# Two causal attentions in one long kernel: PSUM banks by consumer, exponentials of one bank, another order of the work, other stacks and another queue for the row maxima

## What was changed

Of the eight PSUM banks, two slots of two banks (0 to 3) now serve the maxima and the small operations, banks 4, 5 and 6 the exponentials, one bank at a time in turn, and bank 7 the outputs. An exponential covers one bank, so there are twice as many. The planner keeps clocks of TensorE, VectorE and ScalarE and of every slot and bank, and orders maxima, exponentials, products with the values and the small operations by them. The weights and biases of queries and keys are permuted so that the projections come out by dimension and not by head; with that a store of all products that use one part is one transfer with a repeated source (6 in place of 12 for half a batch), and the scratch has the product outermost. All four stacks of the first half are read before the second half is stored. The transfers of the maxima are issued from GpSimd's queue instead of SyncE's, where they had stood behind stores and stacks of six groups.

```diff
-Q_PARTS = (0, 0, 1, 1, 0, 2)
-K_PARTS = (0, 1, 0, 1, 2, 0)
+Q_PARTS = (0, 1, 0, 1, 0, 2)
+K_PARTS = (1, 1, 2, 0, 0, 0)
...
-SLOTS, O_BANKS = 3, (6, 7)
+SLOTS, E_BANKS, O_BANKS = 2, (4, 5, 6), (7,)
 RING = 6
...
             act.wait_ge(g.wqkv_loaded, 16)
-            act.mul(g.b_wqkv[:, 0:P], g.b_wqkv[:, 0:P], SCALE).then_inc(kern_kept, 1)
+            by_dim = lambda a: a.rearrange("p (h d) -> p d h", d=HD)
+            split = lambda a: a.rearrange("p (d h) -> p d h", h=H)
+            act.mul(split(g.b_wqk[:, 0, :]), by_dim(g.b_wqkv[:, 0:P]), SCALE).then_inc(kern_kept, 1)
+            act.copy(split(g.b_wqk[:, 1, :]), by_dim(g.b_wqkv[:, P:2 * P])).then_inc(kern_kept, 1)
             act.wait_ge(kern_turned, 1)
-            act.mul(g.c_wqkv[:, 0:P], ps[:, 0, 0:P], SCALE).then_inc(kern_kept, 1)
-            act.copy(g.c_wqkv[:, P:3 * P], ps[:, 0, P:3 * P]).then_inc(kern_kept, 1)
+            act.mul(split(g.c_wqk[:, 0, :]), by_dim(ps[:, 0, 0:P]), SCALE).then_inc(kern_kept, 1)
+            act.copy(split(g.c_wqk[:, 1, :]), by_dim(ps[:, 0, P:2 * P])).then_inc(kern_kept, 1)
+            act.copy(g.c_wv[:, :], ps[:, 0, 2 * P:3 * P]).then_inc(kern_kept, 1)
             act.copy(g.c_wo[:, :], ps[:, 0, 3 * P:4 * P]).then_inc(kern_kept, 1)
 
...
+        njob, nout, nstep = 0, 0, 0
+        pe_at, pe_tiled, dve_at, act_at = 0, True, 0, 0
+        slot_at, bank_at = [0] * SLOTS, [0] * len(E_BANKS)
+        turned_at, chunk_end, unit_end, kept_at = {}, {}, {}, 0
+        nslot, ndone = 0, 0
+        pvs, late, exp_end = [], [], []
+        TURN_NS, LATENCY, SWITCH = 7500, 260, 110
+        while units or steps or pvs or late:
+            options = []
             if units:
+                gi = chunks[units[0][1]][0]
+                ready = max(slot_at[nslot % SLOTS], dve_at if units[0][0] == "turn" else 0)
+                if gi < RING or gi - RING in chunk_end:
+                    if gi >= RING:
+                        ready = max(ready, chunk_end[gi - RING] + 5000)
+                    options.append((ready, dve_at - 300, "max"))
             if late:
+                ready = max(slot_at[nslot % SLOTS], late[0][0])
+                options.append((ready, dve_at - 200 if len(units) > 12 else dve_at - 400, "late"))
+            if steps and steps[0][1] in turned_at and nstep - ndone < PTS - 1:
+                free = [bank_at[(2 * nstep + j) % len(E_BANKS)] for j in range(2)]
+                options.append((max(turned_at[steps[0][1]], *free), act_at, "exp"))
+            if pvs:
+                waiting = nstep - ndone
+                options.append((max(pvs[0][0], kept_at if pvs[0][1][4] else 0),
+                                pe_at + 900 if waiting < 3 else pe_at - 500 if waiting >= PTS - 2 else pe_at + 300, "pv"))
+            start = max(pe_at, min(o[0] for o in options))
+            _, _, what = min((o for o in options if o[0] <= start + 30), key=lambda o: o[1])
...
+                    pe_at += 20 + n / 2.4 + (120 if u[4] == u[3] // 4 else 0)
+                dve_at = max(dve_at, pe_at + LATENCY) + max_cost(u)
+                slot_at[nslot % SLOTS] = dve_at + 80
...
+                for j in range(2):
+                    act_at = max(act_at, pe_at + LATENCY) + 175 + 0.83 * each
+                    bank_at[(2 * nstep + j) % len(E_BANKS)] = act_at + 80
...
         bank_of = lambda slot: 2 * (slot % SLOTS)
+        step_banks = lambda n: [E_BANKS[(2 * n + j) % len(E_BANKS)] for j in range(2)]
...
                 b, half = divmod(hx, 2)
                 for r in range(3):
                     for w, which in ((0, Q_PARTS), (1, K_PARTS)):
+                        rows = [c for c in range(NPROD) if which[c] == r]
+                        step = rows[1] - rows[0] if len(rows) > 1 else 1
                         sp.wait_ge(part[r], 2 * hx + w + 1)
-                        for c in range(NPROD):
-                            if which[c] == r:
-                                sp.dma_start(scratch[b, w, :, HD * c:HD * c + HD, cols(half)],
-                                             parts[b][:, 2 * half + w, r, :]).then_inc(stored[hx], 16)
+                        sp.dma_start(scratch[b, w].rearrange("c p s -> p c s")[:, rows[0]:rows[-1] + 1:step, cols(half)],
+                                     parts[b][:, 2 * half + w, r:r + 1, :].to_broadcast([P, len(rows), BANK])).then_inc(stored[hx], 16)
 
             def stack(gi, half):
                 b, gr = gi // NG, order[gi % NG]
                 r = gi % RING
-                sp.wait_ge(stored[2 * b + half], 16 * 2 * NPROD)
+                sp.wait_ge(stored[2 * b + half], 16 * 6)
                 for w, dst in ((0, qs), (1, ks)):
-                    src = scratch[b, w].rearrange("(g h o) c s -> g o c h s", h=2, o=2)[gr]
+                    src = scratch[b, w].rearrange("c (d g h o) s -> g o (c d) h s", g=NG, h=2, o=2)[gr]
                     for odd in range(2):
                         sp.dma_start(dst[rows_of(odd, NPROD * HD), r, :, cols(half)], src[odd][:, :, cols(half)]).then_inc(stacked[half][r], 16)
 
             store(0)
-            stack(0, 0)
+            for gi in range(NG):
+                stack(gi, 0)
             store(1)
-            for gi in range(1, NG):
-                stack(gi, 0)
             for gi in range(NG):
                 stack(gi, 1)
             store(2)
             store(3)
-            for gi in range(NG, RING):
+            for gi in range(NG, 2 * NG):
+                if gi >= RING:
+                    sp.wait_ge(scored, 2 * last_step[gi - RING] + 2)
                 stack(gi, 0)
                 stack(gi, 1)
-            for k, (gi, b, gr, c) in enumerate(chunks):
-                if 2 * NG < k <= 2 * NG + 2 * NG - RING:
-                    later = RING + k - 2 * NG - 1
-                    sp.wait_ge(scored, last_step[later - RING] + 1)
-                    stack(later, 0)
-                    stack(later, 1)
-                sp.wait_ge(max_step, 3 * k + 3)
-                if k:
-                    sp.wait_ge(max_stacked, 32 * k)
-                sp.dma_start(scratch_max[k].rearrange("r p q -> p r q"), np3[:, k % 2, :, :]).then_inc(max_stored, 16)
-                sp.wait_ge(max_stored, 16 * k + 16)
-                by_head = scratch_max[k].rearrange("r (h o i) q -> o r h (i q)", o=2, i=4)
-                for odd in range(2):
-                    at = HALF * odd + ROW_MAX
-                    sp.dma_start(qs[at:at + 3, gi % RING, :, cols(c)], by_head[odd]).then_inc(max_stacked, 16)
-            sp.wait_ge(max_stacked, 32 * len(chunks))
 
         @block.gpsimd
         def _(pool):
@@ -965,6 +993,18 @@
             for i in range(4):
                 xs = g.x[:, 4 * i:4 * i + 4, :]
                 pool.tensor_tensor(xs, xs, g.bcast[:, bc_o:bc_o + 1, :].to_broadcast([P, 4, P]), ALU.add).then_inc(bias_added, 1)
+
+            for k, (gi, b, gr, c) in enumerate(chunks):
+                pool.wait_ge(max_step, 3 * k + 3)
+                if k:
+                    pool.wait_ge(max_stacked, 32 * k)
+                pool.dma_start(scratch_max[k].rearrange("r p q -> p r q"), np3[:, k % 2, :, :]).then_inc(max_stored, 16)
+                pool.wait_ge(max_stored, 16 * k + 16)
+                by_head = scratch_max[k].rearrange("r (h o i) q -> o r h (i q)", o=2, i=4)
+                for odd in range(2):
+                    at = HALF * odd + ROW_MAX
+                    pool.dma_start(qs[at:at + 3, gi % RING, :, cols(c)], by_head[odd]).then_inc(max_stacked, 16)
+            pool.wait_ge(max_stacked, 32 * len(chunks))
...
-            def score(slot, n, st):
+            def score(n, st):
                 k = st[1]
                 gi, b, gr, c = chunks[k]
-                r, bank = gi % RING, bank_of(slot)
+                r, banks = gi % RING, step_banks(n)
+                if 2 * n + 1 >= len(E_BANKS):
+                    pe.wait_ge(exped, 2 * n + 2 - len(E_BANKS))
                 stack_ready(k)
                 pe.wait_ge(max_stacked, 32 * k + 32)
...
-                        last = mm(ps[:, bank + odd, off:BANK], ks[rows, r, pair, P * kb:P * kb + P], qs[rows, r, pair, q0:BANK * c + BANK],
-                                  not diag, True, skip_group_check=True)
-                last.then_inc(scored, 1)
+                        mm(ps[:, banks[odd], off:BANK], ks[rows, r, pair, P * kb:P * kb + P], qs[rows, r, pair, q0:BANK * c + BANK],
+                           not diag, True, skip_group_check=True).then_inc(scored, 1)
 
             def mix(job, st, nout, first, n):
-                pe.wait_ge(exped, n + 1)
+                pe.wait_ge(exped, 2 * n + 2)
...
                 elif kind == "s":
                     n, st = rest
-                    act.wait_ge(scored, n + 1)
+                    banks = step_banks(n)
                     if n >= PTS:
                         act.wait_ge(pv_done, job_of[n - PTS] + 1)
-                    bank = bank_of(slot)
                     if st[0] == "win":
```

(126 more changed lines are left out.)

56 lines of the change are left out of this document (21 added, 35 removed).

## What the kernel has to compute

```python
qkv = x @ w_qkv + b_qkv
q, k, v = (heads(t) for t in jnp.split(qkv, 3, axis=-1))       # B, H, S, 8
def _attend(q, k, v, mask):
    scores = jnp.einsum('bhqd,bhkd->bhqk', q, k) * HEAD_DIM ** (-0.5)
    scores = jnp.where(mask[None, None], -jnp.inf, scores)
    w = jax.nn.softmax(scores, axis=-1)
    return jnp.einsum('bhqk,bhkd->bqhd', w, v)
global_mask = diff < 0                                          # diff = i - j
local_mask = (diff < 0) | (diff > WINDOW)                       # WINDOW = 32
out = ctx @ w_out + b_out
```

## The kernel as it stood

| | |
|---|---|
| median of 3 runs | 1316.1 us (1313.82 to 1318.08) |
| the profiled execution's own time | 1312.86 us |
| its span | 1311.1 us |
| busy: TensorE, VectorE, ScalarE, GpSimd | 1049.0, 767.5, 594.8, 81.7 us |
| granted TensorE clock, mean | 0.907 of full speed |
| windowed attention | about 150 to 385 us |
| full attention | about 720 to 1076 us |
| first reduction to maxima, windowed and full | 181.3 and 751.4 us |
| first transfer of maxima into the query stack, windowed and full | 217.8 and 789.6 us |
| one exponential, 128x256 and 128x1024 | 378 and 1043 ns |
| one copy of an output bank, 128x512 | 580 ns |

### Its profile

One profiled execution on the slowest core, in us unless ns is written; L12 is line 12 of the kernel. 1 busy time (PEld: TensorE's weight loads), 2 busy tenths in 40 slices (PEclk: granted clock), 3 DMA queues, 4 the chain that ended last, 5 costly groups with the idle time before them and its releaser, 6 DMA issues. The chain is left out here.

```text
span 1311.1 us, 24712 instructions
## 1 busy us (share of the span) xinstructions
PE 1049.0 (80%) x9225; PEld 741.8 (57%) x9225; DVE 767.5 (59%) x2444; ACT 594.8 (45%) x910; POOL 81.7 (6%) x117
## 2 busy tenths in 40 slices
PE   3898752878879568999998626788887879999997
PEld 1576531535457457999997302232232338999996
DVE  7884441767643656655555335777777646555653
ACT  2554341534645334454542504455654655445541
POOL 3334300000000100000000100000000000000000
PEclk9898895989989887999999858798898998999998
DMA  4104064010022200000000470000000000000001
GB/s 102 17 1 133 25 187 128 5 37 20 5 61 73 65 0 1 1 1 1 1 1 1 129 198 14 2 2 3 26 26 3 4 3 1 1 1 1 1 1 33
DMA packets 51819, 43.22 MB, mean 33 GB/s; under 512 B 6795, under 2 KB 49144, under 8 KB 51704
## 3 DMA queue, kind: packets, MB, share of 16 engines
q1 hardware_dynamic: 51704, 41.65, 11.8%
HBM read 26.18 MB, written 14.02 MB: 31 GB/s over the span
## 5 line engine op out<-in xcount | busy, mean ns | idle before, releaser
L1672 DVE SCALAR_TENSOR_TENSOR r_z<-ps,r_comb,r_z 128x128 f32<-128x128 f32 x512 | 159.4, 342 | 169.6 <-issue 136.4
L1447 PEld LDWEIGHTS ps<-e_w,r_ht 128*128 128x128 f32 x2048 | 247.7, 191 | 10.8
L1447 PE MATMUL ps<-e_w,r_ht 128*128 128x128 f32 x2048 | 248.4, 275 | 0.0
L1232 DVE TENSOR_REDUCE cb_mx<-ps 128x2 f32<-128x1024 f32 (+1 forms) x192 | 175.2, 951 | 80.8 <-PE ps L971 79.7
L1447 PE MATMUL ps<-r_xs,e_w 128*128 128x512 f32 x768 | 212.4, 413 | 0.0
L1530 ACT ACTIVATE r_ht<-ps 128x1024 f32<-128x1024 f32 x128 | 129.7, 1023 | 178.5 <-PE ps L1447 176.5
L1447 PEld LDWEIGHTS ps<-r_xs,e_w 128*128 128x128 f32 x768 | 137.7, 193 | 23.5
L971 PE MATMUL ps<-qs,ks 64*128 64x128 bf16 (+4 forms) x840 | 100.3, 288 | 12.6 <-DVE cb_mx L1232 8.7
L971 PE MATMUL ps<-ks,qs 61*128 61x512 bf16 (+4 forms) x672 | 100.8, 327 | 9.4 <-DVE cb_mx L1232 4.9
L1215 ACT ACTIVATE xn<-ps 128x1024 f32<-128x1024 f32 (+3 forms) x80 | 65.2, 819 | 53.4 <-PE ps L971 52.8
L1215 ACT ACTIVATE cb_pt<-ps 128x1024 f32<-128x1024 f32 (+3 forms) x64 | 52.2, 819 | 79.6 <-PE ps L971 79.6
(11 more groups left out here) (316 smaller groups left out, 1580.9 us busy)
## 6 DMA issues: line engine op xcount, KB each, us to landing
f_w<-in_L_ffn_w SPq DMA_DIRECT2D x16, 512.0 KB, 7.7
scratch<-ab_mixed SPq DMA_DIRECT2D x48, 128.0 KB, 2.4
qs<-scratch SPq DMA_DIRECT2D x64, 96.0 KB, 2.5
ks<-scratch SPq DMA_DIRECT2D x64, 96.0 KB, 2.5
scratch<-cb_mixed SPq DMA_DIRECT2D x48, 128.0 KB, 2.4
x<-n_L_attn_a_hidden_states SPq DMA_DIRECT2D x4, 256.0 KB, 3.8
qs<-scratch_max SPq DMA_DIRECT2D x64, 6.0 KB
la_raw<-in_L_ffn_w SPq DMA_DIRECT2D x1, 1024.0 KB, 8.7
```

Source lines behind the costliest of these rows:

```text
L1232: dve.tensor_reduce(mx[:, k % 2, kc, 2 * pair:2 * pair + 2, q % 4], ps[:, bank:bank + 2, 0:n], AX.X, ALU.max).then_inc(a_used, 1)
L1447: mm = lambda o, l, r, a=True, z=True: pe.matmul(o, l, r, start=a, stop=z)
L1672: dve.scalar_tensor_tensor(z[:, ti, :], ps[:, 4 + k % 2, P * i:P * i + P], comb[:, n % 2, i, e // EG, e % EG:e % EG + 1], z[:, ti, :], ALU ...
```

## A guess before measuring

Engines starve while stacks are built; the steady part is a chain of TensorE, VectorE and ScalarE, none full. Late starts, steady gains, fewer slots and permuted weights: 1316 - 44 - 28 + 5 + 1 = 1250 us, range 1213 to 1286.

## Timing with the edit

Change in run time: -5.7%.

The kernel after took 1240.6 us (median of 4 runs, 1235.74 to 1246.21) against 1315.9 us; the ratio is 0.9429, with a 95% interval of 0.9386 to 0.9472. The profiled execution's span fell from 1311.1 to 1238.0 us, by 73.1 us. Nearly all of that lies in the two attentions.

| us | windowed before | after | full before | after |
|---|---|---|---|---|
| first reduction to maxima | 23.2 | 26.2 | 22.8 | 26.4 |
| first exponential | 63.9 | 41.2 | 64.9 | 42.9 |
| end | 226.0 | 190.2 | 347.4 | 307.1 |
| first exponential to end ("steady part") | 162.1 | 149.0 | 282.5 | 264.2 |

The account below looks back on a forecast made before the run.

Parts of the forecast that it names:

- The late start of each attention: Front of both attentions: maxima's transfer waits in SyncE's queue; own queue and earlier stacks gain 22 us each, 44 in all.
- taking 5 us off the wait: Front of each attention: about the same bytes still move, now beside the first scores, so 22 of 27 us are gained.
- the cost of two slots: Attentions: two slots in place of three for the maxima and one output bank cost some waits, 5 us.
- All first-half stacks ahead of the second store: Front of both attentions: loading these stacks first, with the maxima's own queue, gives the 44 us; no separate size.
- The steady parts: Both attentions: separate banks and a fuller order gain 20 us in the second, 8 in the first; fewer slots cost 5.
- separate banks and a better order: Steady parts: may win some of TensorE's 31.6 us wait for maxima; 20 us in the second attention, 8 in the first.
- ScalarE: One-bank exponentials add 30 us to ScalarE in the second attention, 45 over both; tight but not the limit.
- The 156 ns: ScalarE's exponentials: about 156 ns of each does not depend on its size, so 192 more add 30 us.
- The first stage: First stage: permuted weights add about 1 us.
- The way to the other side: Steady parts: in-order chain stalls at each handover, losing 60 us against 44 gained, about 1332 us; slower had chance 0.07.

## Afterwards

### Why the prediction was right, and where its parts were not

The forecast was 1250 us (1213 to 1286) and faster; measured were 1240.6 us, 75 us less than before. Main cause: the first row maxima of each attention stood 28 to 30 us in SyncE's queue behind stores and stacks, and ScalarE and TensorE stood behind them. Moving those transfers to GpSimd's queue, and nothing else, brought the kernel before from 1316.9 to 1261.5 us, 55 of the 75 us. The other 20 us are the new order and the divided banks. With the queue moved and all first-half stacks read first, the kernel took 1260.2 us; with the new order of the work and the new stores added, in the old banks, 1251.8 us with exponentials over two banks and 1251.3 us with exponentials of one; with the banks divided too, 1240.6 us.

- **The late start of each attention (forecast: 22 us each, 44 in all).** Measured in the traces: 22.7 and 22.0 us. The size was right, but the reason for taking 5 us off the wait was not. It was to be the bytes moving beside the first scores. With the queue alone the same bytes move and the first exponential came 27.9 and 26.9 us earlier, nearly the whole wait. What took some 5 us back is another thing: the first maxima came 3.0 and 3.6 us later than before. With three slots and the old order of the projections put back into the kernel after, they were at 23.0 and 23.1 us again, the first exponential at 35.7 and 39.5 us in place of 41.2 and 42.9 us; which of the two it is was not separated. So the 22 us came out by luck: two errors of 5 us cancelled. The forecast had put the cost of two slots among the waits of the steady part.
- **All first-half stacks ahead of the second store (forecast: part of the same 44 us).** It adds nothing once the maxima have GpSimd's queue: 1260.2 us with both, 1261.5 us with the queue alone. Without that queue, the fewer and larger stores do help: in the kernel after with the maxima back in SyncE's queue the first exponential came 12 us earlier than before in each attention, and the kernel took 1264.3 us. The two remedies remove one wait, so their gains don't add up.
- **The steady parts, from the first exponential to the end of each attention (forecast: 28 us gained, 5 us paid, 23 net).** Measured: 13.1 + 18.3 = 31.4 us. The direction was right and the size 8 us short. The forecast named separate banks and a better order as if each would bring something. The order did, the banks alone did not. With the old order in the new banks the kernel took 1307.9 us, 67 us more than after. With the new order in the old banks it took 1251.3 us, 11 us more than after. With old order and old banks, queue and stack order moved, it took 1260.2 us. So dividing the banks costs 48 us under the old order (with the one-bank exponentials, the permuted weights, the larger stores and the front that came with it; some 10 of the 48 us lie ahead of the first exponentials) and gains 11 us under the new one; the new order gains 9 us in the old banks (with the weights and stores, not separated) and 67 us in the new. Why, as far as the traces bear it out: the old order knows two engines and no banks. In the new banks it left VectorE without scores for 36.6 us in the windowed attention and 55.5 us in the full one, against 12.6 and 14.8 us after. In the old banks that was hardly better, 29.7 and 53.5 us; what the new banks added was TensorE's wait for exponentials in the full attention, 34.3 us against 5.0 us with the old order in the old banks and 20.0 us after. In the windowed attention 13 of the 31 us that the old order cost against the kernel after went with a lower clock of TensorE (0.89 against 0.99 of full speed), as cause or as consequence. That the missing clock of TensorE is the part of the planner that matters, and not the freer place of the products with the values, was not separated.
- **ScalarE (forecast: 30 us more in the full attention, 45 in both, off the path).** Off the path was right: with exponentials over two banks the kernel with the old banks and the new order took 1251.8 us, with exponentials of one bank 1251.3 us. The size was twice too large: ScalarE's busy time in the steady part rose from 162.0 to 177.0 us, 15 us and not 30, and over the span from 594.8 to 618.2 us. That is 78 ns for each of the 192 more instructions. The 156 ns had been worked out from the lengths of single instructions of two sizes, and two of one bank back to back overlap: a pair took 1.08 to 1.09 us, where one over two banks took 1.02 us. The forecast also set the 192 us against a steady part of some 245 us, which took the late start off a stretch that begins behind it (288 less 20 is 268); it was 264 us.
- **The first stage (forecast: 1 us).** The windowed attention began 1.4 us later, but it did so as well (by 1.3 us) with only the queue moved and no weights permuted, and by only 0.3 us with the weights permuted and the old banks. So this term can't be told from the scatter of an execution.
- **The way to the other side (1332 us, the steady parts losing 60 us).** It didn't happen, but with the old order a part of it did: the new banks then had steady parts 33 us longer than before (180.3 and 297.7 us against 162.1 and 282.5 us). What stood against it is the order, and the forecast had no price for that.

The Trainium skill says in "DMA: Bandwidth & Descriptors", section "Issuing engines are not separate DMA queues", that transfers from different engines run on the same 16 DMA engines, and that issuing from several saves only the sequencer's time, "usually small relative to the DMA itself". By that rule moving a queue brings little. Here the measurement decides otherwise: the full attention's first transfer of maxima, of a kind that landed in 1.4 us at the median, waited 28 us for its turn to be issued, and the move alone was worth 55 us over both attentions. What it saved was indeed time in the issuing queue, but that time was twenty times the transfer.

The same page, section "Specifications", puts the first byte at about 1 us from GpSimd and 0.6 us from SyncE. The traces point the same way: a transfer of maxima landed in 2.0 us at the median from GpSimd and in 1.4 us from SyncE. That costs little here. In the steady parts after, TensorE waited 1.2 us for such transfers in the windowed attention and 0.7 us in the full one. At the front of the full attention, the time from the first issue to the first exponential was 6.5 us before and 7.6 us with only the queue moved.

### What to carry to other kernels

Where one queue issues bulk transfers and small ones that gate an engine, read from the timeline when the small one's data was ready and when it was issued: that gap is what a second queue gives back, and once it is gone another order of the bulk transfers adds nothing. Don't divide buffers among consumers without planning the order for the division: in this kernel the divided banks, with what came with them, gained 11 us in the order planned for them and lost 48 us in the old one. An instruction split in two cost less here than the lengths of single ones suggested (78 and not 156 ns), as the halves ran back to back, and nothing of it showed in the time, on an engine that was idle for over a third of the stretch.

### What the runs showed of the hardware that was not expected

Mean lengths of ScalarE's exponentials hide overlap. In the kernel after, 80 exponentials of 128x512 had a mean length of 600 ns, but kept ScalarE busy for 43.6 us, 545 ns each. So 128x1024 took 1.02 us as one instruction and 1.09 us as two of 128x512 back to back, as these rows of before and of after show (start, length, operation, idle before it):

```profile
793.48 1.02 ACT L1215 ACTIVATE cb_pt<-ps 128x1024 f32<-128x1024 f32 x1 [41.19 <-PE ps L971]
```

```profile
740.47 1.09 ACT L1257 ACTIVATE cb_pt<-ps 128x512 f32<-128x512 f32 x2 [0.77 <-PE ps L1011]
```

TensorE's clock rose with the new order. For the same matmuls of the full attention's steady part TensorE's busy time fell from 230.4 to 222.3 us as the granted clock rose from 0.91 to 0.97 of full speed. With the new order in the old banks, it was 217.9 us at 0.97, and the steady part was still longer (280.7 us). These rows are of before and of that run (columns: stretch, length, busy us of TensorE, its weight loads, VectorE, ScalarE and GpSimd, the granted clock, the DMA share, GB/s):

```profile
793.50:1076.00 282.50, 230.36 (x2578) 86.57 (x2572) 193.39 (x313) 161.95 (x224) 0.00 (x0) 0.91 0.03 8
```

```profile
732.40:1013.10 280.70, 217.91 (x2580) 84.55 (x2575) 193.77 (x313) 175.70 (x416) 24.50 (x45) 0.97 0.05 15
```

So the faster clock alone did not shorten the stretch: TensorE worked 12 us less there and the stretch was 2 us shorter. Nor did the clock follow TensorE's share of busy time, which was 82% before and 78% in that run. Why it rose stays open, and with it how much of the 31 us in the steady parts of the kernel after came from it.
